# Experts of an adjacency network in two parts of four graphs each, and the zero blocks of the second part written one per tile

**Profiler page.** One profiled execution on the slowest core, in us unless ns is written; L12 is line 12 of the kernel. 1 busy time (PEld: TensorE's weight loads), 2 busy tenths in 40 slices (PEclk: granted clock), 3 DMA queues, 4 the chain that ended last, 5 costly groups with the idle time before them and its releaser, 6 DMA issues.

```text
span 918.2 us, 24494 instructions
## 1 busy us (share of the span) xinstructions
PE 814.0 (89%) x7496; PEld 735.5 (80%) x7496; DVE 635.3 (69%) x2220; ACT 566.1 (62%) x1304; POOL 485.1 (53%) x696
## 2 busy tenths in 40 slices
PE   1999998999999977889599887989889899999997
PEld 1788886888878865667477687989889799999997
DVE  4558887788787886787477945555654477777773
ACT  1646775777767655667468523646446777777775
POOL 1315787888888665593005677777770242222220
PEclk9989998999999997999899998989989999999999
DMA  9640614245050235677878769868766400101011
GB/s 368 284 184 2 275 48 185 70 173 205 33 225 30 87 113 161 201 236 234 250 209 226 202 230 326 250 200 245 213 200 207 122 2 2 48 2 47 2 48 47
DMA packets 90419, 142.13 MB, mean 155 GB/s; under 512 B 9812, under 2 KB 72788, under 8 KB 88244
## 3 DMA queue, kind: packets, MB, share of 16 engines
q1 hardware_dynamic: 82100, 123.78, 39.9%
q0 software_dynamic: 8192, 16.79, 6.2%
HBM read 105.15 MB, written 29.36 MB: 146 GB/s over the span
## 4 chain that ended last, share of the span: by engine, by line
PE 51%; POOL 19%; DVE 13%; issue 10%; DMA 3%; ACT 2%; SPq 2%; DVEq 0%; POOLq 0%; ACTq 0%
PE ps L1202 12%; POOL work L941 9%; PE ps L784 5%; PE ps L1489 5%; PE ps L800 5%; POOL expert_rows L541 4%; PE ps L1190 3%; PE ps L1212 3%; PE ps L1511 3%; PE ps L1073 3%; PE ps L1499 2%; PE ps L772 2%; DMA x<-in_x 2%; POOL work L1408 1%; PE ps L1505 1%
## 5 line engine op out<-in xcount | busy, mean ns | idle before, releaser
L541 POOL DMA_INDIRECT expert_rows<-work x128 | 135.4, 1058 | 46.1 <-issue 26.2
L941 POOL DMA_INDIRECT work<-expert_out,work x128 | 133.3, 1041 | 43.7 <-issue 37.0
L1489 PE MATMUL ps<-work,adjT 128*128 128x129 f32 x1024 | 134.1, 285 | 13.1 <-DVE work L1293 13.1
L1489 PEld LDWEIGHTS ps<-work,adjT 128*128 128x128 f32 x1024 | 124.9, 198 | 13.1 <-issue 13.1
L1073 PE MATMUL ps<-work,adjT 128*128 128x128 f32 x1024 | 131.7, 285 | 0.0
L1073 PEld LDWEIGHTS ps<-work,adjT 128*128 128x128 f32 x1024 | 126.7, 202 | 0.0
L1202 PE MATMUL ps<-work 128*128 128x128 f32 x1024 | 125.9, 276 | 0.0
L1202 PEld LDWEIGHTS ps<-work 128*128 128x128 f32 x1024 | 120.4, 193 | 0.0
L1127 DVE TENSOR_TENSOR work<-adjT,ws 128x512 f32<-128x512 f32 x128 | 88.3, 691 | 46.0 <-PE ps L1202 45.3
L1174 ACT ACTIVATE work<-ps,btab 128x128 f32<-128x128 f32 x256 | 80.1, 363 | 43.1 <-PE ps L1202 40.3
L812 ACT ACTIVATE adjT<-ps,eb 128x512 f32<-128x512 f32 x92 | 58.2, 684 | 56.7 <-PE ps L784 56.5
(11 more groups left out here) (191 smaller groups left out, 1794.2 us busy)
## 6 DMA issues: line engine op xcount, KB each, us to landing
adjT<-in_adjT SPq DMA_DIRECT2D x65, 512.0 KB, 5.6
adjT<-in_adjT SPq DMA_DIRECT2D x7, 4096.0 KB, 14.0
adjT<-expert_rows SPq DMA_DIRECT2D x46, 256.0 KB, 3.1
expert_out<-work SPq DMA_DIRECT2D x46, 256.0 KB, 3.4
adjT<-in_wr SPq DMA_DIRECT2D x16, 512.0 KB, 3.5
work<-ew SPq DMA_DIRECT2D x46, 128.0 KB
expert_rows<-work SPq DMA_DIRECT2D x18, 256.0 KB, 2.3
out<-x SPq DMA_DIRECT2D x4, 1024.0 KB, 3.8
```

Of the source, the lines that this page charges most:

```text
L541: G.indirect_dma_start(xs_rows, bass.IndirectOffsetOnAxis(slot[:, ring, k, i:i + 1], 0), zhl[:, ring, i, :], None).then_inc(r_scat[phase(t ...
L941: G.indirect_dma_start(yg[:, par, i, k, :], None, y_rows[q], bass.IndirectOffsetOnAxis(places[:, par, i, k:k + 1], 0)).then_inc(c_gath[par ...
L1489: mm = M.matmul(ps[:, t.s % 2, 0:D + 1], adjT[:, p, i, m * P:(m + 1) * P], xn[:, p * TB + m, :], start=(m == 0), stop=(m == TB - 1))
```

**Starting point.**

| what | value |
|---|---|
| median of 3 runs | 918.04 us (916.22 to 918.84) |
| the profiled execution's own time | 920.08 us |
| its span in the trace | 918.2 us |
| busy: PE, DVE, ACT, POOL | 89%, 69%, 62%, 53% of the span |
| mean granted clock of TensorE | 0.96 |
| chain that ended last | PE 51%, POOL 19%, DVE 13%, issue 10%, DMA 3% |

**Computes.**

```python
# x: (8, 1024, 128), adj: (8, 1024, 1024); eight graphs of 1024 rows
x = x + gnn0(layernorm(x), adj)        # stage A: adj @ x, two dense layers
xn = layernorm(layernorm(x)) * gamma + beta          # stage B
top_vals, top_idx = top_k(xn @ Wr + br, 2)           # 2 of 8 experts per row
w = softmax(top_vals)
for e in range(8):
    y += w_full[..., e] * (gelu(xn @ W1[e] + b1[e]) @ W2[e] + b2[e])
x = x + y
x = x + gnn1(layernorm(x), adj)        # stage C: normalised Laplacian, softplus
x = x + ffn1(layernorm(x))             # stage D: one expert per 128 rows, by graph id
```

**Patch.** The two parts get the row tiles 0 to 31 and 32 to 63 (graphs 0 to 3 and 4 to 7), so 23 expert tiles each; the total of 46 stays. The counts and tables of part 0 are made at step 52 instead of step 68, those of part 1 still at step 84, which is step 9 of stage B. The nine transfers of zeros of part 1, which Sync issued all at once ahead of the load of expert tile 27, are now issued from tile 12 on: the tail block there, then one expert's block ahead of the load of each of the tiles 13 to 20.

```diff
-TPS = (48, 16)
-T0S = (0, 48)
+TPS = (32, 32)
+T0S = (0, 32)
 NTS = tuple((2 * n * P + E * (TS - 1)) // TS for n in TPS)
...
-        def route_end_sp(sp, q):
-            base, end = R0S[q], R0S[q] + E * CAPS[q]
+        def pad_tail(sp, q):
+
+            end = R0S[q] + E * CAPS[q]
             if q == 0:
                 sp.wait_ge(r_zero, 1)
             sp.dma_start(xs_rows[end:end + TS, :].rearrange("(s p) c -> p s c", p=P), zrow).then_inc(r_padded[q], 16)
+
+        def pad_expert(sp, q, e):
+
+            low = R0S[q] + e * CAPS[q]
             sp.wait_ge(r_pad, q + 1)
-            for e in range(E):
-                low = base + e * CAPS[q]
-                first = sp.value_load(pad[0:1, q, e:e + 1], min_val=low, max_val=low + CAPS[q] - TS)
-                sp.dma_start(xs_rows[bass.ds(first, TS), :].rearrange("(s p) c -> p s c", p=P), zrow).then_inc(r_padded[q], 16)
+            first = sp.value_load(pad[0:1, q, e:e + 1], min_val=low, max_val=low + CAPS[q] - TS)
+            sp.dma_start(xs_rows[bass.ds(first, TS), :].rearrange("(s p) c -> p s c", p=P), zrow).then_inc(r_padded[q], 16)
...
+        PAD_AT = 12
...
-                    if j == N0S[1] - 4:
-                        route_end_sp(sp, 1)
+                    if j == PAD_AT:
+                        pad_tail(sp, 1)
+                    if PAD_AT < j <= PAD_AT + E:
+                        pad_expert(sp, 1, j - PAD_AT - 1)
...
-            route_end_sp(sp, 0)
+            pad_tail(sp, 0)
+            for e in range(E):
+                pad_expert(sp, 0, e)
             stage_b_sp(sp)
```

**Predicted.** Bound by stage B's expert tiles (3.08 us each, plus tile 27's stall), then stage C's gathers: 9.8 - 2.5 - 1 = 6 us gained, part 0's tables perhaps 1 to 2 more; 918 becomes about 911 us, range 902 to 917.

**Outcome.** Change in run time: -0.59%.

| what | before | after |
|---|---|---|
| median | 917.81 us (916.22 to 918.84, 4 runs) | 912.39 us (910.73 to 913.20, 4 runs) |
| ratio | | 0.9941, 95% interval 0.9923 to 0.9959 |
| profiled execution: its own time, span | 920.08 us, 918.2 us | 912.40 us, 910.5 us |
| mean granted clock of TensorE | 0.96 | 0.975 |

The account below looks back on a forecast made before the run.

Parts of the forecast that it names:

- a gain between stages A and B: End of stage A: the tables of part 0 leave its crowded end and may give 1 to 2 us.
- the stall at tile 27: Stage B: VectorE's 8.79 us idle before tile 27's copy goes, gaining 8.8 us and about 1 us of slower tiles around it.
- the price of the spread blocks: Stage B: nine blocks at 2 us are 18 us of issue, mostly hidden; 1 to 4 us stay.
- three tiles loaded ahead: Stage B: tiles already loaded hide 9 us of the spread blocks' 18 us of issue.
- the spare time of Sync and the DMA: Stage B: slack in eight tiles hides some 5 to 8 us of the spread blocks' issue.
- The issue time: Sync's queue before: nine zero blocks issued from about 435 to 454 us, some 2 us each.
- gathers that begin earlier bring nothing: Stage C: first gathers some 41 us earlier, almost nothing gained, as GpSimd waits for graph 0's statistics from VectorE's fixed step.
- the gathers set the pace: Stage C: GpSimd's gathers set the pace up to 671.71 us; those behind the wait gain only what stage B gains.
- The larger tables of part 1: Stage B, on VectorE: they cost 1 us more.

**Why the prediction came out right, and what in it was wrong.**

The forecast was 911 us from 918, and 912.39 us from 917.81 was measured (ratio 0.9941, 0.9923 to 0.9959). The mechanism was right in its outline: a stall goes, spread blocks cost something for it, earlier gathers bring nothing. That the sum came near is in part luck: the cost of the spread blocks was put at 1 to 4 us where the trace shows 7.3, and in the profiled execution this was made up by a gain between stages A and B that was put at 1 to 2 us where it shows 4.2, and which the times bear out in no more than a small part.

**The main cause of the 5.4 us** is the order of the nine zero blocks in Sync's queue. They no longer stand in one burst ahead of the load of expert tile 27, so the stall there is gone (tiles 26 to 28 take 6.9 us instead of 18.2); but they still take Sync's time, so most of it comes back where they stand now (tiles 16 to 20 take 19.6 us instead of 12.4). Spreading them without the even split gave 3.8 us (0.9959, 0.9935 to 0.9983); the even split without spreading them gave 0.9985 (0.9958 to 1.0012). Giving them to ScalarE, with the old split, gave about 10.5 us (0.9886, 0.9857 to 0.9915).

This rests on the times. The traces, one execution of each kernel, don't place the gain there: from the copy of tile 12 to the end of the program the kernel before took 517.5 us, the spread alone 517.3 us and the change 516.6 us, while with the blocks on ScalarE it was 510.5 us (old split) and 511.6 us (even split). So the large gain of taking the blocks off Sync stands in the traces too, and the 3.8 us of merely spreading them don't; where these lie stays open.

**Right: the stall at tile 27 goes.** 8.8 us of idle time and about 1 us around it were counted; 11.3 us went in tiles 26 to 28, and 2.8 us of slower tiles followed, for which no run gives the reason. With the blocks still in one burst and only the split changed, the stall stood at tile 19, with 8.40 us of idle time.

**Wrong: the price of the spread blocks.** The prediction said that three tiles loaded ahead would hide 9 us of it and the spare time of Sync and the DMA 5 to 8 us, so that 1 to 4 us would stay. 7.3 us stayed. There was no lead of three tiles: in the kernel before the load of tile 17 went out 6.8 us ahead of its copy and that of tile 26 only 4.8 us, with 3.1 us of landing in it. Nor did Sync have spare time: it sent a load every 3.5 us in this stretch and waited 1.2 us in 31, while a tile needs 3.1 us, so a transfer put between its loads isn't free, wherever it stands there. The trace of before showed both. The issue time was misread too: the burst ran from 442.98 to 454.10 us, 1.24 us a block, and not from 435 us at 2 us a block. That the price is for the greater part Sync's time and not bandwidth was shown by issuing the same blocks from ScalarE: four tiles took 13.7 us instead of 19.6 (12.4 with no blocks), with the DMA engines at 274 instead of 237 GB/s and the loads landing in 3.2 instead of 3.1 us. With the old split in both, the kernel took 0.9886 of before with the blocks on ScalarE and 0.9959 with them spread on Sync. The Trainium skill says in "DMA: Bandwidth & Descriptors", section "Issuing engines are not separate DMA queues", that issuing from several engines saves only the sequencer's time, which is usually small beside the transfer. The first half agrees with this trace; here that time, 1.24 us a block beside 3.1 us from a load's issue to its landing, was the limit.

**Right: gathers that begin earlier bring nothing.** The forecast had them 41 us earlier, at 447 us; they began 33.9 us earlier, at 454.57, as the store of expert tile 22 went out only at 450.44 us, and GpSimd stood 28.8 us instead of 3.2 for graph 0's statistics, which VectorE makes at a fixed step. From there to the statistics of graph 6 it took 148 us in both. That the gathers set the pace up to there was right as well, but not that the time would follow them alone: with stage C's gathers, joining and statistics set four steps further ahead of its products, the gathers ended 8.6 us earlier, TensorE had 20 row tiles instead of 16 left to multiply behind them, and the kernel took 0.9953 of before, no better than the change.

**Not settled: the place of the tables.** The larger tables of part 1 were to cost 1 us, which was right (1.0 us between tiles 9 and 12). For part 0 a gain of 1 to 2 us was forecast from leaving the end of stage A. In the profiled executions the way from row tile 38 to expert tile 12 was 4.2 us shorter, the larger tables included; in the four other kernels with the even split and early counts it was 3.3 to 4.1 us shorter, in the two others with the old split 1.3 and 1.4 us. So the traces show some 2 to 3 us for the split there. The times bear out less. The split made 0.9985 with the burst (0.9958 to 1.0012), 0.9982 with the spread (0.9941 / 0.9959) and 1.0020 with the blocks on ScalarE (0.9906 / 0.9886); and with counts and tables of part 0 put back to their old steps the changed kernel took 0.9929, no more than the change. So the split gives nothing that these times can tell from nothing; two or three microseconds stay open.

**What to carry to other kernels.**

When transfers are moved within one engine's queue, count that engine's time per tile first. If its loads go out less often than the tiles could use them (here every 3.5 us against 3.1), and little more than a landing time ahead of their use, the queue is the limit, and spreading work over it turns one stall into many small ones. Moving the transfers to a queue with spare time is worth more, here about 10 us against 4. A forecast that comes near by its sum may still hold two wrong terms that cancel. And an input that is ready 34 us earlier is worth nothing while its consumer waits for a fixed step of another engine's program.

**What the runs showed of the hardware.**

A zero block of 256 KB with its address read from a table cost Sync 1.24 us of queue time (nine in 11.1 us), though its own record lasts 0.4 us; in the chain of the change the reading of the address stands beside it with 0.5 to 0.8 us. The same blocks from ScalarE's queue delayed four tiles by 1.3 us, and the fourteen from tile 12 to 26 by 1.8 us, where from Sync's queue they delayed them by 7.0 us. One profiled execution can mislead about small terms: up to row tile 38, where the kernels are still alike, those profiled here differed by up to 3.4 us, and the two of the old split without a burst came to tile 12 some 1.4 us sooner than that of before, counted from there, with the same work in between.

The clock between stages A and B, from the rows of busy time in three stretches (PE, PEld, DVE, ACT, POOL, granted clock, DMA share, GB/s), first before, then after:

```profile
320.00:340.00 20.00, 16.21 (x135) 13.51 (x135) 16.72 (x72) 12.20 (x27) 12.64 (x18) 0.91 0.44 135
340.00:360.00 20.00, 13.98 (x124) 11.24 (x122) 11.11 (x52) 9.29 (x15) 15.83 (x19) 0.82 0.45 138
360.00:380.00 20.00, 17.00 (x180) 12.23 (x180) 14.36 (x48) 11.84 (x16) 9.70 (x9) 0.84 0.52 154
```

```profile
320.00:340.00 20.00, 19.17 (x186) 16.85 (x184) 15.70 (x86) 14.97 (x34) 14.25 (x22) 1.00 0.11 37
340.00:360.00 20.00, 13.77 (x149) 10.19 (x150) 14.31 (x61) 11.24 (x15) 14.25 (x15) 1.00 0.58 183
360.00:380.00 20.00, 16.20 (x209) 12.40 (x206) 16.38 (x52) 12.60 (x17) 10.63 (x10) 1.00 0.68 203
```

After the change the clock stayed at the upper level (2.4 GHz) in these stretches, where before it spent part of the time at the lower (1.2 GHz). Before, TensorE was busy for only 1.68 us of the four from 326 to 330 us, while VectorE was busy for 3.90 us of them, first with part 0's return addresses; the granted clock was 0.87 there and 0.71 in the four microseconds behind. Busy times at unlike clocks don't compare directly: from 340 to 360 us TensorE did 124 instructions in 13.98 us before and 149 in 13.77 us after. In that stretch the granted clock was 0.74 to 0.83 in the four kernels that make the counts and tables of part 0 at steps 68 to 70, and 0.91 or 1.00 in the five that make the counts at step 52 (1.00 in the change and with its blocks on ScalarE). By the times none of this was worth an amount that can be told from nothing.
